# Token-by-token 8-bit quantisation of two channel-major tensors in a decoder block

### What is the reference?

```python
def bitlinear(x, W, act_bits=8):
    ws = jnp.mean(jnp.abs(W)) + EPS
    Wq = jnp.clip(jnp.round(W / ws), -1.0, 1.0) * ws
    Qb = 2.0 ** (act_bits - 1) - 1.0
    s = Qb / jnp.clip(jnp.max(jnp.abs(x), axis=-1, keepdims=True), EPS, None)
    xq = jnp.clip(jnp.round(x * s), -Qb - 1.0, Qb) / s
    return jnp.einsum('btd,od->bto', xq, Wq)
...
    h = rmsnorm(x, norm_w)
    xp = bitlinear(h, input_proj_w)
    xc = depthwise_conv1d(xp, conv_w, conv_b, d_conv // 2)[:, :T]
    dt = jnp.clip(jax.nn.softplus(bitlinear(xc, dt_proj_w)), 0.001, 1.0)
    bc = bitlinear(xc, x_proj_w)            # b_t, c_t
    alpha = jnp.exp(jnp.clip(dt * A, -10.0, 0.0))
    # h: running sum of dt * b_t, decayed by alpha
    y = jax.nn.silu(hseq * jnp.tanh(c_t))
    return residual + bitlinear(y, out_proj_w)
```

### What was edited?

The per-channel-tile maxima, the diagonals and the multiply-and-round passes on VectorE are gone. A token half (128 tokens) of all eight tiles is transposed in f32 into a two-bank PSUM area, which holds 128 tokens by 1024 channels. VectorE reduces that over its free axis to the maximum and makes the scale; ScalarE multiplies by the scale, which is now one number for each partition, and adds the rounding constant; TensorE transposes back; ScalarE subtracts the rounding constant and writes bf16. The same is done for `y`. The former banks `one` and `two` are now this one area, so x's transposes and the output product use it too. A row of scales for all partitions now comes from a product whose weights are one column broadcast, against the identity. The orders of steps on all engines are changed to suit.

```diff
-        one = ps("one", [P, D])
-        two = ps("two", [P, D])
+        two = ps("two", [P, INNER])
+        two_k = two[:].rearrange("p (c t) -> p c t", c=KI)
...
     # ScalarE
+            def conv_rounded(b, i):
+                wait(act, m2_done, b, 3 * i + 3)
+                s.activation(xc[:, :, i * P:(i + 1) * P], two_k, ACT.Identity, scale=s2[:, i:i + 1], bias=rnd[:, 0:1]).then_inc(cf_done.sem, 1)
+            def conv_channels(b, i):
+                wait(act, conv_full, b, 3 + i)
+                wait(act, big_full, b - 1)
+                s.activation(xq[:, :, i * P:(i + 1) * P], two_k, ACT.Identity, bias=rnd[:, 1:2]).then_inc(xq_done.sem, 1)
+            def y_rounded(b, i): ...
+            def y_channels(b, i): ...
...
     # VectorE
-                wait(dve, taps_done, b, 8 * half + 8)
-                t.tensor_reduce(am[:, half], xc[:, 4 * half:4 * half + 4].rearrange("p c t -> p t c"), axis=AX.X,
-                                op=ALU.max, apply_absolute_value=True).then_inc(am_done.sem, 1)
-            def conv_scales(b): ...
-            def conv_quantised(b): ...
+            def conv_scales(b, i):
+                m, r, q = (a[:, i:i + 1] for a in (m2, r2, s2))
+                wait(dve, conv_full, b, 1 + i)
+                t.tensor_reduce(m, two[:], axis=AX.X, op=ALU.max, apply_absolute_value=True).then_inc(m2_done.sem, 1)
+                wait(dve, m2_done, b, 3 * i + 1)
+                t.tensor_scalar(r, m, EPS, 1.0 / QMAX8, ALU.max, ALU.mult).then_inc(m2_done.sem, 1)
+                wait(dve, m2_done, b, 3 * i + 2)
+                t.reciprocal(q, r).then_inc(m2_done.sem, 1)
-            def y_maximum(b, half): ...
-            def y_quantised(b): ...
...
     # VectorE's body
+                at(mixer_out, b)
                 at(conv, b + 2, 0)
-                at(largest, b + 1, 1)
-                at(conv, b + 2, 1)
-                at(prefix, b + 1, 1)
-                at(conv_scales, b + 2)
-                at(finite, b + 1, 1)
                 at(mixer_norm, b)
                 at(ffn_out, b - 1)
-                at(conv_quantised, b + 2)
+                at(conv, b + 2, 1)
+                at(conv_scales, b + 2, 0)
+                at(conv_scales, b + 2, 1)
                 at(wkv, b)
                 at(product_out, b + 2, DT_OUT, 0)
-                at(y_maximum, b + 1, 0)
-                at(y_maximum, b + 1, 1)
                 at(product_out, b + 2, DT_OUT, 1)
...
     # TensorE
+            def as_row(columns, row):
+                for i in range(TT):
+                    last = t.matmul(row[:, i * P:(i + 1) * P], columns[:, i:i + 1].broadcast_to([P, P]), ident[:], start=True, stop=True)
+                return last
+            def conv_tokens(b, i):
...
+                for k in range(KI):
+                    if i == 0 and k % 4 == 0:
+                        wait(pe, taps_done, b, 2 * k + 8)
+                    last = t.transpose(two[:, k * P:(k + 1) * P], xc[:, k, i * P:(i + 1) * P], ident[:])
+                last.then_inc(conv_full.sem, 1)
+            def conv_channels(b, i):
+                if i == 0:
+                    wait(pe, cf_done, b)
+                else:
+                    wait(pe, xq_done, b, 1)
+                for k in range(KI):
+                    last = t.transpose(two[:, k * P:(k + 1) * P], xc[:, k, i * P:(i + 1) * P], ident[:])
+                last.then_inc(conv_full.sem, 1)
+            def y_tokens(b, i): ...
+            def y_channels(b, i): ...
...
     # TensorE's body
-                at(conv_scales, b + 2)
                 at(ffn_last, b - 1)
                 at(keys, b)
+                at(conv_tokens, b + 2, 0)
+                at(conv_tokens, b + 2, 1)
+                at(conv_channels, b + 2, 0)
+                at(conv_channels, b + 2, 1)
+                at(conv_rows, b + 2)
                 at(products, b + 2, DT_OUT, 0)
                 at(products, b + 2, DT_OUT, 1)
```

More of the change, by code:

```diff
@@ L145, in build @@
         u = tiles(area["u"], KI)
-        am = tiles(area["am"], 2)
+        yf = [ah[:, 4 * i:4 * i + 4] for i in range(TT)]
         v, ek, ekv = (tiles(area[n], KD) for n in ("v", "ek", "ekv"))
@@ L317, in build @@
         ly = [tiles(area[n][:, i * TT * D:(i + 1) * TT * D], TT) for n in ("xp", "u") for i in range(2)]
-        lbn = area["am"][:, 0:LB * TT * 6].rearrange("p (b t s) -> p b t s", b=LB, t=TT)
-        lmv = area["am"][:, 64:64 + LB * TT * 2].rearrange("p (b t s) -> p b t s", b=LB, t=TT)
-        lrs = area["am"][:, 96:96 + LB * TT].rearrange("p (b t) -> p b t", b=LB)
+        lbn = area["rdt"][:, 0:LB * TT * 6].rearrange("p (b t s) -> p b t s", b=LB, t=TT)
+        lmv = area["rdt"][:, 64:64 + LB * TT * 2].rearrange("p (b t s) -> p b t s", b=LB, t=TT)
+        lrs = area["rdt"][:, 96:96 + LB * TT].rearrange("p (b t) -> p b t", b=LB)
         last_in, last_out = [sig(f"last_in{i}", 32) for i in range(LB)], [sig(f"last_out{i}", 16) for i in range(LB)]
@@ L531, in prologue @@
                 dt_b(1, 1)
+                state(1, 0)
+                state(1, 1)
                 mixer_rsqrt(0)
@@ L549, in body @@
                 at(conv, b + 2, 0)
+                at(state, b + 1, 0)
                 at(conv, b + 2, 1)
@@ L646, in x_transposed @@
                 wait(act, ss_done, b)
-                s.activation(xqt, one[:].bitcast(BF16).rearrange("p (c t) -> p c t", c=KD), ACT.Copy).then_inc(xqt_done.sem, 1)
+                s.activation(xqt, two[:, 0:D].bitcast(BF16).rearrange("p (c t) -> p c t", c=KD), ACT.Copy).then_inc(xqt_done.sem, 1)
                 wait(act, onx_full, b, 2)
                 wait(act, big_read, b - 1, 4)
-                s.activation(area["r1"], one[:, 0:T], ACT.Identity, scale=ws["in"]).then_inc(r1_done.sem, 1)
+                s.activation(area["r1"], two[:, D:D + T], ACT.Identity, scale=ws["in"]).then_inc(r1_done.sem, 1)
             def conv_tap(b, half):
@@ L661, in conv_tap, with softplus_exp @@
                     s.activation(z[:, m], xp[:, m, 1:1 + T], ACT.Identity, scale=pcol("cw", TAPS * m + 1)).then_inc(tapm_done.sem, 1)
+            def conv_rounded(b, i):
[5 more added lines that the diff above has]
+                s.activation(xq[:, :, i * P:(i + 1) * P], two_k, ACT.Identity, bias=rnd[:, 1:2]).then_inc(xq_done.sem, 1)
             def row_scales(b):
-                wait(act, qs_done, b)
+                if isinstance(b, int) and b == 0:
+                    act.wait_ge(inv_done.sem, order.index("x") + 1)
+                wait(act, conv_full, b, 5)
                 wait(act, big_read, b - 1)
-                s.activation(area["rdt"], one[:, T:2 * T], ACT.Identity, scale=ws["dt"]).then_inc(rb_done.sem, 1)
-                s.activation(area["rx"], one[:, T:2 * T], ACT.Identity, scale=ws["x"]).then_inc(rb_done.sem, 1)
-            def softplus(b, half):
+                s.activation(area["rdt"], two[:, 0:T], ACT.Identity, scale=ws["dt"]).then_inc(rb_done.sem, 1)
+                s.activation(area["rx"], two[:, 0:T], ACT.Identity, scale=ws["x"]).then_inc(rb_done.sem, 1)
+            def softplus_exp(b, half):
                 t = z[:, 4 * half:4 * half + 4]
@@ L674, in softplus, with softplus_log @@
                 s.activation(t, t, ACT.Exp).then_inc(ez_done.sem, 1)
+            def softplus_log(b, half):
+                t = z[:, 4 * half:4 * half + 4]
                 wait(act, ez_done, b, half + 1)
                 s.activation(t, t, ACT.Ln, bias=1.0).then_inc(dt_done.sem, 1)
+            def softplus(b, half):
+                softplus_exp(b, half)
+                softplus_log(b, half)
             def alpha(b, half):
@@ L702, in silu, with y_rounded, y_channels @@
                 s.activation(t, t, ACT.Silu).then_inc(sy_done.sem, 1)
+            def y_rounded(b, i):
+                wait(act, m3_done, b, 4 * i + 3)
+                s.activation(yf[i], two[:].rearrange("p (c t) -> p c t", c=KI // 2), ACT.Identity, scale=s3[:, i:i + 1], bias=rnd[:, 0:1])\
+                    .then_inc(yf_done.sem, 1)
+            def y_channels(b, i):
+                wait(act, y_full, b, 3 + i)
+                wait(act, y_full, b - 1)
+                s.activation(yq[:, :, i * P:(i + 1) * P], two_k, ACT.Identity, bias=rnd[:, 1:2]).then_inc(yq_done.sem, 1)
             def keys(b):
@@ L760, in prologue @@
                 weight_sum("x")
+                conv_rounded(0, 0)
+                conv_rounded(0, 1)
+                conv_channels(0, 0)
+                conv_channels(0, 1)
+                row_scales(0)
                 weight("x", range(count["x"]))
-                row_scales(0)
                 x_squares(1)
@@ L776, in prologue @@
                 sum_abs(0, 1)
+                conv_rounded(1, 0)
+                conv_rounded(1, 1)
+                conv_channels(1, 0)
+                conv_channels(1, 1)
                 row_scales(1)
@@ L785, in prologue @@
                 alpha(1, 1)
+                y_rounded(0, 0)
+                y_rounded(0, 1)
+                y_channels(0, 0)
```

(154 more changed lines are left out.)

140 lines of the change are left out of this document (46 added, 94 removed).

### Where does the old version spend its time?

The page is one execution under the profiler, slowest core; times in us unless marked ns, Lnnn a source line. Parts: engine busy times, 40 slices in busy tenths (PEclk is TensorE's granted clock), DMA queues, the critical chain, the costliest instruction groups (busy, mean ns, idle before and its releaser), DMA issues.

```text
span 1169.1 us, 11573 instructions
## 1 busy us (share of the span) xinstructions
PE 605.3 (52%) x3826; PEld 423.8 (36%) x3834; DVE 918.7 (79%) x1298; ACT 619.2 (53%) x886; POOL 335.8 (29%) x239
## 2 busy tenths in 40 slices
PE   0214430326146845784678358836873695492900
PEld 0103320214135623652465146514651573352500
DVE  1877789788999889988998899789988987715055
ACT  7796480380436636562756375627572745453633
POOL 1200012201423333332433342334244226131311
PEclk9856675668668977897789678867996798695955
DMA  9403240010002000200020002000100100104025
GB/s 364 194 0 144 91 144 0 1 54 1 0 1 73 1 0 19 72 1 18 1 72 2 18 1 72 0 18 0 54 0 18 35 20 18 55 1 180 1 102 203
DMA packets 18394, 59.82 MB, mean 51 GB/s; under 512 B 1712, under 2 KB 1712, under 8 KB 15280
## 3 DMA queue, kind: packets, MB, share of 16 engines
q1 hardware_dynamic: 18352, 59.29, 13.6%
HBM read 46.70 MB, written 12.58 MB: 51 GB/s over the span
## 4 chain that ended last, share of the span: by engine, by line
DVE 49%; PE 23%; issue 13%; ACT 9%; POOL 3%; DMA 1%; DVEq 0%; SPq 0%; ACTq 0%; POOLq 0%
PE big L1353 8%; DVE work L974 6%; PE pair L1467 4%; PE hid L1457 4%; DVE work L1021 3%; DVE work L1121 3%; DVE work L1042 3%; ACT work L597 3%; PE two L1416 2%; DVE work L1005 2%; DVE work L1055 2%; DVE work L1065 2%; DVE work L1027 2%; DVE work L1048 2%; DVE work L1129 2%
## 5 line engine op out<-in xcount | busy, mean ns | idle before, releaser
L485 POOL TENSOR_TENSOR work<-work 128x512 f16<-128x512 f32 x64 | 84.2, 1316 | 236.2 <-ACT work L748 236.2
L1353 PE MATMUL big<-work,w_dt 128*128 128x256 bf16 x512 | 91.0, 362 | 109.1 <-DVE work L1005 72.0
L1353 PE MATMUL big<-work,w_x 128*128 128x256 bf16 x1024 | 127.4, 287 | 8.7 <-issue 4.9
L1457 PE MATMUL hid<-work,w_late 128*128 128x256 f16 x1024 | 125.8, 278 | 3.7 <-DVE work L1155 2.8
L1467 PE MATMUL pair<-w_late,work 128*128 128x512 f16 x512 | 126.1, 394 | 3.1 <-POOL work L485 3.1
L1353 PEld LDWEIGHTS big<-work,w_x 128*128 128x128 fp8e4 x1024 | 105.8, 104 | 27.3 <-issue 10.2
L1353 PEld LDWEIGHTS big<-work,w_dt 128*128 128x128 fp8e4 x512 | 65.0, 129 | 137.1 <-issue 115.1
L1457 PEld LDWEIGHTS hid<-work,w_late 128*128 128x128 f16 x1024 | 101.6, 100 | 27.2 <-DVE work L1155 3.6
L974 DVE SCALAR_TENSOR_TENSOR work<-work,pk 128x256 f32<-128x256 f32 x128 | 99.0, 842 | 3.5 <-POOL work L463 3.5
L738 ACT ACTIVATE work<-hid,pk,sc 128x256 f32<-128x256 f32 x128 | 66.7, 556 | 43.5 <-PE hid L1457 43.5
L1467 PEld LDWEIGHTS pair<-w_late,work 128*128 128x128 f16 x512 | 51.9, 102 | 63.6 <-issue 14.4
(11 more groups left out here) (188 smaller groups left out, 1569.6 us busy)
## 6 DMA issues: line engine op xcount, KB each, us to landing
work<-x SPq DMA_DIRECT2D x16, 512.0 KB, 5.6
work<-w SPq DMA_DIRECT2D x8, 1024.0 KB, 4.9
work<-wx SPq DMA_DIRECT2D x7, 1024.0 KB, 24.0
w_late<-wdt SPq DMA_DIRECT2D x4, 1024.0 KB, 14.3
work<-ctxt SPq DMA_DIRECT2D x8, 512.0 KB, 4.1
x_dram<-work SPq DMA_DIRECT2D x8, 512.0 KB, 3.0
y_dram<-work SPq DMA_DIRECT2D x16, 256.0 KB, 2.0
work<-x_dram SPq DMA_DIRECT2D x8, 512.0 KB, 6.1
```

Source lines behind the costliest of these rows:

```text
L485: g.tensor_tensor(hl[:, o], h[:, o], hh[:, o], ALU.subtract).then_inc(hl_done.sem, 1)
L1353: last = t.matmul(big[use % NB][:, j], w[:, k, n0 + j * P:n0 + (j + 1) * P], rhs[:, k], start=(k == 0), stop=(k == kn - 1))
L1457: last = t.matmul(hid[i][:], w1v[:, k, m * P:(m + 1) * P], part_[:, k], start=(k == 0 and n == 0), stop=(k == KD - 1 and n == 1))
```

### How fast was the old version?

| | before |
|---|---|
| median of 3 runs | 1170.87 us (1169.43 to 1170.91) |
| profiled execution, its own time | 1171.03 us |
| span of the profile | 1169.1 us |
| PE busy (TensorE products) | 605.3 us, 52% |
| PEld busy (TensorE weight loads) | 423.8 us, 36% |
| DVE busy (VectorE) | 918.7 us, 79% |
| ACT busy (ScalarE) | 619.2 us, 53% |
| POOL busy (GpSimd) | 335.8 us, 29% |
| chain of waits, by engine | DVE 49%, PE 23%, issue 13%, ACT 9%, POOL 3% |

### What did the forecast say?

The prediction took VectorE to bound the loop: about 88 us less work there, minus some 44 us of new idling, should leave a gain of 44 to 55 us, so 1118 us, between 1070 and 1158.

### Faster or slower?

Change in run time: -2.4%.

The changed kernel takes 1141.43 us (median of 4 runs, 1139.91 to 1142.47) against 1170.15 us for the kernel before: a ratio of 0.9755, 95% interval 0.9744 to 0.9767, or 28.7 us less.

The account below looks back on a forecast made before the run.

Parts of the forecast that it names:

- The prices of the new work: Whole run: 512 f32 transposes on TensorE some 103 us, ScalarE's 64 passes about 70, VectorE's 32 PSUM maxima an estimated 39.
- VectorE's relief: Maxima, xc rounding and scale multiplications leave VectorE (126.6 us), new maxima come (39): about 88 us less, 11 per sequence.
- The smaller operations that had been left out: Smaller operations removed from and added to VectorE, which the forecast left out of its sum, giving them no size.
- The added waiting: VectorE idles at the end of each loop pass, about 5.5 us for each sequence, 44 us in all.
- VectorE bounds the loop: In the loop VectorE is the limit: busy 89.78 us of a 100 us stretch, TensorE 64.14, ScalarE 57.31.
- The wait until the second scale: End of a loop pass: xc's quantisation runs in series, about 13 us; VectorE idles about 5.5 us until the second scale.
- VectorE would idle longer only until the second scale of xc: VectorE idles 44 us there; the tail and the waits around the feed-forward output were to hardly change.
- The way to the other side: TensorE, fed by ScalarE and VectorE, becomes the limit; another 8 us wait per sequence gives about 1180 us; slower: chance 0.11.

### Why the forecast held in direction and fell short in size

The forecast was 1118 us, a gain of 52; measured were 1141 us, a gain of 28.7. The main cause of the outcome is that VectorE's work was only about half of what a pass cost. In the kernel before, with VectorE made 81.1 us lighter and nothing added on any engine, the time fell by 39.6 us: 5.0 us a pass for 11.0 us less work. The changed kernel shows the same proportion, 7.2 us a pass for 14.6 us less work, and the rest became waiting. The part of the change that gained is that of xc: with only y changed the kernel took 1175.2 us (the kernel before 1170.2), and with xc changed as well, in the same loop orders, 1138.7 us, the pass falling from 115.9 to 105.5 us for 11.8 us less work on VectorE. So half is an average: the 8.1 us a pass that y took from VectorE paid nothing, the 11.8 us of xc nearly all. That is what xc gives on top of y; xc alone was not run.

- **How xc gave it.** The chain of steps that quantises xc (transposes, maximum, scale, rounding, transposes back, from engine to engine) did not get shorter: from the first convolution tap to the first dt product it took 40.1 us with only y changed and 40.6 with both. But VectorE no longer multiplies and rounds at its end. The 8 to 10 us of the decaying average's scans, which come next in VectorE's order, ran behind the chain and kept the dt products unread, so that TensorE stopped for 5.5 us between their halves; now they run while TensorE and ScalarE end the chain, and TensorE does not stop. This is read from the timelines of the two runs, not from a run made for it.
- **The prices of the new work were right in sum.** The forecast put 512 transposes on TensorE at 103 us, 64 passes on ScalarE at 70 us (1.1 us each, for which it showed no row) and 32 maxima on VectorE at 39 us. The four transposing groups took 32.1 + 31.5 + 21.7 + 18.6 = 103.9 us, the four ScalarE groups 73.6 us, the two maxima 39.0 us. For the transposes there is luck in it: at one price of 0.20 us, those of xc took 0.25 us each and those of y 0.16.
- **VectorE's relief was put too low**, at 88 us; its busy time fell by 115.9 us. The smaller operations that had been left out (four groups of diagonals, the rounding of y, the reductions of the transposed maxima) come to some 44 us net, and the instructions that stayed took some 16 us longer in sum, the prefix scans above all (82.4 us instead of 41.4).
- **The added waiting was put too low by more**, at 44 us; VectorE idled 85.7 us more. The two errors, 28 us too little relief and 42 us too little waiting, cancel in part: that the measured time lies as near to 1118 us as it does is in part luck.
- **"VectorE bounds the loop", by its 89.78 us of 100, was only half true.** An engine busy 90% of a stretch still hands work to others and waits for it; here a saved microsecond was worth half of one, as the run without new work shows.
- **The wait until the second scale was sized well.** 5.5 us a sequence were forecast for VectorE waiting on the serial steps of xc; in the loop it waited 4.6 us a pass for the token transposes. The 45.5 us of the whole run agree with the forecast 44 only because 12.6 of them are one wait in the prologue. The chain took 16.6 us from the last convolution tap to the first dt product, where some 13 were forecast.
- **The step that failed is that VectorE would idle longer only until the second scale of xc**, with nothing else waiting more. It waits again at the end of the same chain: in one pass of the changed kernel 4.6 and 1.5 us for the dt products, and 2.7 us for the products behind them. Over the run the waits for the dt and x products rose from 14.8 to 62.8 us. Part of this rise comes with any lighter VectorE: with nothing added anywhere they rose to 33.3 us. A wait of 23.8 us for ScalarE's absolute values appeared too. It came with y: with only y changed it took 3.9 us a pass, and it was absent in the kernel before and in the run without new work. The absolute values now stand behind y's last step on ScalarE and go into the tile that y's steps use; which of the two delays them was not tested.
- **After the change the chain of xc costs its full length, VectorE's own work a part of its length.** With only 2 of 8 transposes in each of the four steps of xc, the chain got 4.5 us shorter, the pass 5.1, and the kernel took 1111.0 us, 30.4 less. With GpSimd's sums and products cut short VectorE had 13.0 us a pass less to do, and the pass got 4.5 us shorter, GpSimd's own saving included.
- **The prologue lost 7.6 us**, which the forecast did not see. The first sequence's token transposes stand behind the weight sum of x on TensorE and ScalarE, and VectorE waits 12.6 us for them; with only y changed the prologue lost 3.6 us. Five loop passes gained 28.5 us, the tail 9.3.
- **The way to the other side**, TensorE and ScalarE becoming the limit until the gain is used up, did not come: VectorE's added waiting took some 86 us of a relief of 116. As half of a relief is lost even where these two get no new work, the loss does not show that their new work was too much. The new orders are not what won: put on the kernel before by themselves they made it 4.8% slower.

### What carries over to other kernels?

Moving work off the busiest engine pays where another engine waits for that work, or for what stands behind it in the queue: look for that wait and price it, not the busy time that is freed. In queues that run in order, put new steps on "idle" engines only after looking at which later step of that queue someone else is waiting for. Try the halves of such a change apart: here one half, tried alone, gained nothing.

### What did the runs show of the hardware that was not expected?

TensorE's clock falls in the serial chain. The stretch from the first transposes of xc to the second scale, and the stretch from there to the first dt product, in the kernel after (PEclk is the third column from the end):

```profile
645.60:652.00 6.40, 3.08 (x12) 2.28 (x12) 1.77 (x4) 1.20 (x1) 0.00 (x0) 0.50 0.00 0
652.00:662.30 10.30, 5.14 (x21) 4.25 (x22) 9.13 (x19) 3.43 (x3) 0.00 (x0) 0.50 0.00 0
```

The granted clock is 0.50 throughout, the lower level of 1.2 GHz; TensorE had waited 3.75 us for the last tap and then waits about 3 us ahead of most steps. Eight f32 transposes take 1.97 us there; the same eight for y, right behind a row of products, took 1.04 us, as this line of the timeline shows:

```profile
568.46 1.04 PE L1447 MATMUL two<-ident,work 128*128 128x128 f32 x8
```

The granted clock of that stretch was 1.00. By these two durations the three full steps of eight and the four late tiles of the first cost an estimated 3.4 us a pass more than at the upper level.

VectorE's prefix scans took four times as long beside GpSimd's products. The timeline of the kernel after, first four scans with GpSimd at rest, then four with it at work:

```profile
603.23 2.41 DVE L1090 TENSOR_TENSOR_SCAN work<-work,cst 128x256 f32<-128x256 f32 x4
...
614.09 2.74 POOL L472 TENSOR_TENSOR work<-work 128x1024 f32<-128x1024 f32 x1
...
614.60 9.66 DVE L1090 TENSOR_TENSOR_SCAN work<-work,cst 128x256 f32<-128x256 f32 x4
...
616.90 2.62 POOL L475 TENSOR_TENSOR work<-work 128x1024 f32<-128x1024 f32 x1
...
619.49 2.73 POOL L459 TENSOR_TENSOR work<-work 128x1024 f32<-128x1024 f32 x1
```

A scan takes 0.60 us alone and 2.4 us beside GpSimd, about as long as one of GpSimd's operations, as if each scan waited for one of them to end. The maxima of y, which read PSUM, kept their 1.21 us with GpSimd at work. The Trainium skill, page "SBUF — State Buffer", section "Who interferes with whom", says that a VectorE instruction with two SBUF inputs contends with a GpSimd instruction that reads SBUF, and that the port pair they share is an exclusive lock. The 9.66 us against 2.41 agree with that.
